# A six-deep order of tasks for the attention scan, routing in groups of four token tiles, and the last expert's rows gathered apart

**Profiler page.** The page is one execution under the profiler, slowest core; times in us unless marked ns, Lnnn a source line. Parts: engine busy times, 40 slices in busy tenths (PEclk is TensorE's granted clock), DMA queues, the critical chain, the costliest instruction groups (busy, mean ns, idle before and its releaser), DMA issues. The chain is left out here.

```text
span 3012.3 us, 107706 instructions
## 1 busy us (share of the span) xinstructions
PE 2732.8 (91%) x43962; PEld 2238.4 (74%) x43962; DVE 2064.4 (69%) x4693; ACT 1490.7 (49%) x4367; POOL 1708.6 (57%) x2484
## 2 busy tenths in 40 slices
PE   4699999999999999999999999999999998359993
PEld 2488888888888888888888888888878886337772
DVE  3578778787878787888878887888777775401112
ACT  2355555555555555555555555555555553101110
POOL 3666666666666666666666666666666662330004
PEclk9799999999999999999999999999999999579996
DMA  2000000000000000000000000000000000212323
GB/s 105 11 10 6 13 6 13 6 13 6 13 6 13 6 13 6 13 6 13 6 13 6 13 6 13 6 13 6 13 6 13 6 6 9 89 70 93 106 73 92
DMA packets 44108, 70.94 MB, mean 24 GB/s; under 512 B 3952, under 2 KB 32752, under 8 KB 42992
## 3 DMA queue, kind: packets, MB, share of 16 engines
q1 hardware_dynamic: 35312, 50.59, 5.2%
q0 software_dynamic: 3072, 8.39, 0.8%
q10 hardware_dynamic: 5248, 5.24, 0.5%
HBM read 47.44 MB, written 16.78 MB: 21 GB/s over the span
## 5 line engine op out<-in xcount | busy, mean ns | idle before, releaser
L629 POOL TENSOR_SCALAR k_p<-k_ss 128x4 f32<-128x4 f32 x64 | 12.3, 193 | 538.9 <-ACT junk L613 538.9
L490 ACT ACTIVATE raw<-bank 128x512 f32<-128x512 f32 x256 | 152.2, 594 | 232.4 <-PE bank L460 232.4
L1058 PE MATMUL bank<-gated,wo_sb 128*128 128x512 f32 x512 | 248.8, 609 | 0.9 <-issue 0.9
L955 ACT ACTIVATE u_sb<-bank,k_g 128x128 f32<-128x128 f32 x512 | 167.8, 367 | 151.9 <-PE bank L984 139.3
L587 POOL TENSOR_TENSOR g_m<-upto,g_hl 128x1024 fp32r<-128x1024 f32 x128 | 240.6, 1899 | 2.5 <-POOL g_hl L581 0.4
L460 PE MATMUL bank<-x_hi,w_hi 128*128 128x512 f32 x512 | 226.8, 443 | 9.5 <-DVE w_lo L440 7.2
L990 DVE SCALAR_TENSOR_TENSOR state<-state,gate,bank 128x128 f32<-128x128 f32 x512 | 158.7, 340 | 106.6 <-PE bank L974 105.3
L965 ACT ACTIVATE o_q<-bank,q_e 128x128 f32<-128x128 f32 x512 | 159.8, 367 | 142.9 <-PE bank L931 142.9
L940 DVE SCALAR_TENSOR_TENSOR resid<-bank,gate,v_n 128x128 f32<-128x128 f32 x512 | 156.9, 344 | 78.4 <-PE bank L922 43.5
L1814 POOL DMA_INDIRECT y_g<-expert_rows,get_u x32 | 30.5, 954 | 310.1 <-DMA expert_rows<-y_sb 300.6
L460 PE MATMUL bank<-x_hi,w_lo 128*128 128x512 f32 x512 | 202.6, 396 | 0.0
(11 more groups left out here) (264 smaller groups left out, 8086.2 us busy)
## 6 DMA issues: line engine op xcount, KB each, us to landing
w_sb<-w SPq DMA_DIRECT2D x16, 1024.0 KB, 8.7
w_sb<-w_heads SPq DMA_DIRECT2D x16, 512.0 KB, 4.0
slot_rows<-oacc SPq DMA_DIRECT2D x5, 1024.0 KB, 8.1
d_sb<-slot_rows SPq DMA_DIRECT2D x8, 640.0 KB, 10.7
expert_rows<-y_sb ACTq DMA_DIRECT2D x8, 640.0 KB, 9.1
w_sb<-w_heads SPq DMA_DIRECT2D x16, 256.0 KB, 3.0
wo_sb<-w_out SPq DMA_DIRECT2D x16, 256.0 KB, 2.6
x_all<-x SPq DMA_DIRECT2D x4, 512.0 KB, 5.2
```

Source lines behind the costliest of these rows:

```text
L955: act.activation(u_sb[:, r, :], scan_cols(r, 1), ACT.Copy, scale=k_g[:, ring(it, 2), c, r:r + 1]).then_inc(s["u_ready"], 1)
L1058: last = pe.matmul(bank[2 + m][:, :], wo_sb[:, r, m * P:(m + 1) * P], gated[:, r, :], start=(r == 0), stop=(r == RV - 1))
```

**Starting point.**

| what | us |
|---|---|
| median of three runs | 3013.61 |
| the profiled execution's own time | 3014.06 |
| span of its profile | 3012.3 |
| PE busy in the span | 2732.8 (91%) |
| DVE, POOL, ACT busy in the span | 2064.4, 1708.6, 1490.7 |
| PE busy of the 160 us from 1000 us on | 155.81 |
| last accumulation of part two ends (DVE) | 2552.24 |
| last PE matmul of the last expert ends | 2962.26 |

**Reference program.**

```python
qkvz = jnp.einsum('bsh,ph->bsp', x, W_qkvz)
ba = jnp.einsum('bsh,ph->bsp', x, W_ba)
mixed = lax.conv_general_dilated(mixed, conv_w, window_strides=(1,), padding=[(KCONV - 1, 0)], ...)
mixed = jax.nn.silu(mixed).transpose(0, 2, 1)
beta = jax.nn.sigmoid(b)
g = -jnp.exp(A_log) * jax.nn.softplus(a + dt_bias)
def step(state, ts):
    q_t, k_t, v_t, g_t, b_t = ts
    state = state * g_t[..., None, None]
    kv_mem = jnp.einsum('bhk,bhkv->bhv', k_t, state)
    delta = b_t[..., None] * (v_t - kv_mem)
    state = state + jnp.einsum('bhk,bhv->bhkv', k_t, delta)
    o_t = jnp.einsum('bhk,bhkv->bhv', q_t, state)
    return (state, o_t)
...
core = core * lax.rsqrt(jnp.mean(core * core, axis=-1, keepdims=True) + EPS)
core = core * (1.0 + norm_w) * jax.nn.silu(z)
attn = jnp.einsum('bsv,hv->bsh', core, W_out)
...
probs = jax.nn.softmax(xr @ Wg, axis=-1)
gate_vals, expert_idx = jax.lax.top_k(probs, K)
...
pos = jnp.sum((jnp.cumsum(oh, axis=0) - 1) * oh, axis=1)
kept = pos < C
...
h = jax.nn.relu(jnp.einsum('ecd,edf->ecf', dispatched, w1))
expert_out = jnp.einsum('ecf,efd->ecd', h, w2)
out = jnp.einsum('ks,ksm->sm', combine_weights, rerouted)
```

**Patch.** All engine loops are written out. The task lists of part two are ordered anew over six iterations. On PE (`-` and `+` lists cut to the triangular inverse and its surroundings):

```diff
 def rounds(eng, n):
-    yield 0
-    with eng.Fori(1, n) as i:
-        yield i
+    yield from range(n)
...
-        if i2:
-            pe_inv(pe, i2, 6)
-            pe_inv(pe, i2, 7)
-        if i3:
-            pe_qs(pe, i3, 3)
-            pe_tr(pe, i3, 3, 0)
-            pe_tr(pe, i3, 3, 1)
-        if i2:
-            pe_inv(pe, i2, 8)
-        if i3:
-            pe_ktu(pe, i3, 3, 0)
-            pe_ktu(pe, i3, 3, 1)
-            pe_au(pe, i3, 3)
-        if i2:
-            pe_inv(pe, i2, 9)
...
+            pe_inv(pe, i3, 6)
+        if i2:
+            pe_decay(pe, i2, 1)
+        if i3:
+            pe_inv(pe, i3, 7)
+        if i4:
+            pe_tr(pe, i4, 3, 0)
+            pe_qs(pe, i4, 3)
+            pe_tr(pe, i4, 3, 1)
+        if i3:
+            pe_inv(pe, i3, 8)
+        if i4:
+            pe_ktu(pe, i4, 3, 0)
+            pe_ktu(pe, i4, 3, 1)
+        if i2:
+            pe_ktrans(pe, i2)
+        if i4:
+            pe_au(pe, i4, 3)
+        if i3:
+            pe_inv(pe, i3, 9)
+        if i4:
+            pe_z(pe, i4, 1, i2)
+            pe_ot(pe, i4, 0)
...
-        for h in range(NK - 1):
-            for k in range(NG, 2 * NG):
-                step(eng, (h, k), (h, k - 1), (h, k - 2), (h, k - 3))
...
+        for n in range(NIT + 5):
+            step(eng, *((0, n - d) if 0 <= n - d < NIT else None for d in range(6)))
```

Part three goes in four groups of four tiles: x is loaded straight into `x1`, the norm is written straight into `xn3`, the copies by ScalarE (`o_tile`) and GpSimd are gone, and a group's slots are known before the next group's:

```diff
+            def positions(b):
...
+                pe.matmul(bank[7][:, cols], before[:, :], oh_sum[:, tiles, :].rearrange("p i e -> p (i e)"), start=True, stop=False)
+                pe.matmul(bank[7][:, cols], ones[:, :], run[:, tiles, :].rearrange("p i e -> p (i e)"), start=False, stop=True).then_inc(s["route_pe"], 1)
...
+            residual(0)
+            residual(1)
+            normed(0)
+            normed(1)
+            routed(0)
+            residual(2)
+            routed(1)
+            normed(2)
+            residual(3)
+            normed(3)
+            routed(2)
+            routed(3)
...
+            scatter(range(0, 2))
+            rstds(2)
+            scatter(range(2, 4))
+            rstds(3)
+            scatter(range(4, NCH))
+            pool.wait_ge(s["got_ready"], 1)
+            pool.wait_ge(s["y_stored"][0], NE // 2 * 16)
+            pool.wait_ge(s["y_stored"][1], (NE // 2 - 1) * 16)
             for i in range(NCH):
...
+                    pool.indirect_dma_start(out=y_g[k][:, i, :], out_offset=None, in_=expert_rows,
+                                            in_offset=bass.IndirectOffsetOnAxis(ap=get_u[:, i, k:k + 1], axis=0)).then_inc(s["gathered"][i], 16)
+            pool.wait_ge(s["scattered"], NCH * TOPK * 16)
+            pool.wait_ge(s["y_stored"][1], NE // 2 * 16)
             for i in range(NCH):
...
+                pool.indirect_dma_start(out=y_last[:, i, :], out_offset=None, in_=last_rows,
+                                        in_offset=bass.IndirectOffsetOnAxis(ap=last_u[:, i:i + 1], axis=0)).then_inc(s["gathered"][i], 16)
```

More of the change, by code:

```diff
@@ L1041, in dve_gate @@
             dve.wait_ge(s["nw_ready"], head(it) + 1)
+        wait(dve, s["z_done"], it, RV, r + 1)
         wait(dve, s["ot_ready"], it, RV, r + 1)
@@ L1087, in pe_step @@
             pe_ks(pe, i3, 0, 1)
+            pe_inv(pe, i3, 10)
             pe_qs(pe, i3, 0)
[L1089 to L1090 removed]
+        if i1:
+            pe_project(pe, i1, 0)
         if i3:
@@ L1100, in pe_step @@
             pe_vtrans(pe, i2, 0)
+        if i4:
+            pe_ot(pe, i4, 1)
         if i3:
@@ L1119, in pe_step @@
             pe_ktu(pe, i3, 1, 1)
+        if i1:
+            pe_project(pe, i1, 1)
         if i4:
@@ L1150, in pe_step, with act_step @@
-        if i2:
-            pe_inv(pe, i2, 5)
+    def act_step(act, i1, i2, i3, i4, i5, i6):
+        if i4:
+            act_oq(act, i4, 0)
+        if i1:
+            act_wsplit(act, i1, 0)
+        if i2:
+            act_raw(act, i2, 0)
+        if i4:
+            act_u(act, i4, 1, 0)
+            act_u(act, i4, 1, 1)
+            act_oq(act, i4, 1)
         if i3:
-            pe_z(pe, i3, 0, i1)
-            pe_ks(pe, i3, 3, 0)
-            pe_ks(pe, i3, 3, 1)
+            act_blk(act, i3)
@@ L1169, in pe_step @@
         if i2:
-            pe_inv(pe, i2, 9)
-        if i3:
-            pe_z(pe, i3, 1, i1)
+            act_raw(act, i2, 3)
+        if i4:
+            act_u(act, i4, 2, 0)
+            act_u(act, i4, 2, 1)
+            act_oq(act, i4, 2)
         if i2:
-            pe_inv(pe, i2, 10)
-    def act_step(act, i1, i2, i3, i4):
+            act_tanh(act, i2, 0)
+        if i5:
+            act_osquares(act, i5, 0)
         if i2:
             act_decay(act, i2, 0)
-        if i1:
-            act_wsplit(act, i1, 0)
-            act_wsplit(act, i1, 1)
+        if i5:
+            act_osquares(act, i5, 1)
+            act_osquares(act, i5, 2)
+            act_osquares(act, i5, 3)
@@ L1182, in act_step @@
+        if i4:
+            act_zsplit(act, i4, 1)
+        if i3:
+            act_zsplit(act, i3, 0)
+        if i2:
+            act_tanh(act, i2, 1)
+        if i4:
+            act_ztanh(act, i4, 0)
         if i2:
             act_decay(act, i2, 1)
+        if i4:
+            act_u(act, i4, 3, 0)
+            act_u(act, i4, 3, 1)
+            act_oq(act, i4, 3)
+        if i3:
+            act_inv8(act, i3)
+        if i1:
+            act_wsplit(act, i1, 2)
+            act_wsplit(act, i1, 3)
@@ L1184, in act_step @@
+        if i2:
+            act_tanh(act, i2, 2)
+            act_tanh(act, i2, 3)
+        if i3:
+            act_inv9(act, i3)
+        if i4:
+            act_ztanh(act, i4, 1)
+        if i2:
             act_ksquares(act, i2)
+        if i3:
+            act_inv10(act, i3)
+        if i2:
+            act_kkeep(act, i2)
         if i3:
@@ L1201, in act_step @@
-        if i3:
-            act_zsplit(act, i3, 0)
+            dve_silu(dve, i3, 3)
+        if i2:
+            dve_wsplit(dve, i2, 3)
+        if i4:
+            dve_state(dve, i4, 0, 0)
+            dve_state(dve, i4, 0, 1)
+        if i3:
+            dve_v(dve, i3, 0)
+        if i4:
+            dve_resid(dve, i4, 1, 0)
+            dve_resid(dve, i4, 1, 1)
+        if i5:
+            dve_gate(dve, i5, 1)
+        if i3:
+            dve_v(dve, i3, 1)
+        if i4:
+            dve_o(dve, i4, 0)
@@ L1203, in act_step @@
+        if i3:
+            dve_qkm(dve, i3)
+            dve_at(dve, i3, 0)
+            dve_at(dve, i3, 1)
+            dve_at(dve, i3, 2)
+            dve_at(dve, i3, 3)
+        if i4:
+            dve_state(dve, i4, 1, 0)
         if i2:
-            act_blk(act, i2)
-        if i1:
-            act_raw(act, i1, 1)
+            dve_conv(dve, i2, 0, 2)
+        if i4:
+            dve_state(dve, i4, 1, 1)
         if i3:
-            act_u(act, i3, 2, 0)
+            dve_inv0(dve, i3)
+            dve_blk(dve, i3)
+            dve_inv1(dve, i3)
@@ L1209, in act_step @@
+        if i4:
+            dve_resid(dve, i4, 2, 0)
+            dve_resid(dve, i4, 2, 1)
+            dve_o(dve, i4, 1)
+            dve_zsplit(dve, i4, 0)
         if i2:
-            act_pw1(act, i2)
+            dve_conv(dve, i2, 0, 3)
+        if i5:
+            dve_acc(dve, i5, 0)
         if i3:
-            act_oq(act, i3, 2)
-            act_zsplit(act, i3, 1)
+            dve_inv2(dve, i3)
         if i2:
-            act_pw2(act, i2)
-        if i1:
-            act_raw(act, i1, 2)
+            dve_conv(dve, i2, 1, 2)
+            dve_conv(dve, i2, 1, 3)
@@ L1236, in act_step @@
[L1236 to L1249, removed]
+            dve_inv3(dve, i3)
         if i1:
             dve_wsplit(dve, i1, 0)
+        if i4:
+            dve_state(dve, i4, 2, 0)
+        if i5:
+            dve_acc(dve, i5, 1)
@@ new lines, in dve_step @@
+        if i3:
+            dve_inv4(dve, i3)
+        if i2:
+            dve_silu(dve, i2, 0)
+        if i4:
+            dve_state(dve, i4, 2, 1)
+            dve_o(dve, i4, 2)
+        if i3:
+            dve_inv5(dve, i3)
+        if i2:
+            dve_conv(dve, i2, 2, 2)
+        if i4:
+            dve_resid(dve, i4, 3, 0)
+            dve_resid(dve, i4, 3, 1)
+        if i3:
+            dve_inv6(dve, i3)
+            dve_inv7(dve, i3)
+        if i2:
+            dve_conv(dve, i2, 2, 3)
+            dve_silu(dve, i2, 1)
@@ L1252, in dve_step @@
+        if i4:
+            dve_zsplit(dve, i4, 1)
+        if i2:
+            dve_conv(dve, i2, 3, 2)
+        if i4:
+            dve_z(dve, i4, 0)
+        if i2:
+            dve_conv(dve, i2, 3, 3)
+        if i4:
+            dve_state(dve, i4, 3, 0)
+        if i1:
+            dve_wsplit(dve, i1, 1)
+            dve_wsplit(dve, i1, 2)
+        if i4:
+            dve_o(dve, i4, 3)
+            dve_state(dve, i4, 3, 1)
         if i3:
             dve_start(dve, i3)
-            dve_resid(dve, i3, 0, 0)
@@ L1333, in dve_step, with pool_step @@
[L1333 to L1348, removed]
+            dve_z(dve, i4, 1)
```

(168 more changed lines are left out.)

410 lines of the change are left out of this document (119 added, 291 removed).

**After the run.** The edit saved 2.4% of the run time.

The median of four runs went from 3013.64 to 2941.61 us, 72.0 us less; the ratio is 0.9758, with a 95% interval of 0.9741 to 0.9775. The span of the profiled execution went from 3012.3 to 2940.0 us.

The account below looks back on a forecast made before the run. The prediction took PE to bound part two and something else each of the other two places changed. Its terms gave 3013.6 - 28 - 43 - 14 = 2928 us, with a range of 2898 to 2960 us.

Parts of the forecast that it names:

- Routing and scatters: Between the last accumulation and the last scatter's landing: routing in groups lets scatters start early, the last landing 43 us earlier.
- Part two: PE's waits for the inverse, about 0.73 us a step, at most 47 us over 64 steps, get filled; 28 us counted.
- The tail: Kernel's end: gathers start when the seventh expert's rows are stored; despite 16 more gathers, it ends 14 us earlier.
- The experts: The experts' matmuls, where PE works without a gap: they were to stay as they were.

**Why the prediction was right on the whole, and 14 us too low.**

The main cause of the 72 us is part three, and in it the scatters. With part three changed alone the kernel took 2962.1 us, 50.9 us less than the 3013.0 us before; and when in the changed kernel the scatters were held until all tiles were routed, it took 2967.0 us instead of 2941.6 us. So 25.4 us, the largest single piece, come from letting the 32 indirect DMAs that scatter the rows start while the later groups are still being routed. The rest of the 42.5 us between the start of part three and the first expert's rows in SBUF, 17 us, is mostly routing that is itself shorter: with the scatters held, the last slots were known 56.7 us after the start of part three, and before the change 72.6 us after it. How much of this the dropped copies give and how much the groups of four, no run separates.

**Routing and scatters: forecast 43 us, measured 42.5 us.** The prediction had the first scatter some 25 us after part two and the last group's scatters behind its routing. The first started 26.9 us after it. That step was right. The last scatters were not held by their routing, though: the last slots were known at 2586.6 us and the last scatter was issued at 2602.0 us, so GpSimd's own pace of 1.27 us (the prediction read it as 1.23 us, dividing 31 intervals by 32), with two norm steps in between, set the end. The routing ended earlier than the forecast needs and the scatters took longer, so the agreement to 0.5 us is in part luck.

**Part two: forecast 28 us, measured 20.8 us, and 4 of those from somewhere else.** This is the term that was mis-sized. The prediction took the 0.73 us that PE waited in each step as what the new order could fill, 47 us in all, and counted 28 us for it, with new waits and a longer filling of the pipeline as the reasons for the discount. New waits did not come: the waits fell from 36.7 us to 2.8 us in 1900 us. But the usual step went from 37.80 to 37.52 us only, because PE's busy time grew, a cost for which the prediction had no term. In those 1900 us it rose from 1856.0 to 1889.4 us; part of that is only that more steps fit in. Taken by the mean steps of 37.83 and 37.59 us, our estimate is 0.43 us more busy time a step (36.95 to 37.38 us), against 0.67 us less waiting. With the old order written out and part three new the kernel took 2956.5 us, so the new order gives 14.9 us. Filling one wait was worth nearly what it showed: with the pair of decay matmuls taken out from between the inverse's stages 6 and 7, the 0.53 us wait came back, the step went to 38.02 us and the kernel to 2968.9 us. Filling has to be the right work, however. When in the old order four matmuls that covered the gap between the inverse's stages 7 and 8 were moved into the wait ahead of stage 7, a wait of the same 0.5 us came up ahead of stage 8, and the kernel took 2956.9 us, no less than before that move. Part of the added busy time is the price of the decay pair's place, 0.67 us instead of 0.48 us for the pair. The rest, 0.2 to 0.3 us a step, is spread over the new neighbours, as two lists of PE's timeline show. First the changed kernel:

```profile
1008.89 1.13 PE L700 MATMUL bank<-q_s,k_s 128*128 128x128 f32 x8
1009.86 0.60 PE L675 MATMUL bank<-ident,v_s 128*128 128x128 f32 x4
...
1011.24 1.16 PE L692 MATMUL bank<-k_s 128*128 128x128 f32 x8
1012.24 0.39 PE L973 MATMUL bank<-u_sb,k_d 128*128 128x128 f32 x2
...
1016.68 0.61 PE L983 MATMUL bank<-u_sb,attn 128*128 128x128 f32 x4
1017.41 0.74 PE L857 MATMUL bank<-blk,blk_t 32*32 32x32 f32 x64
```

then the kernel before:

```profile
1017.94 1.06 PE L701 MATMUL bank<-q_s,k_s 128*128 128x128 f32 x8
1018.83 0.61 PE L984 MATMUL bank<-u_sb,attn 128*128 128x128 f32 x4
1019.28 1.06 PE L693 MATMUL bank<-k_s 128*128 128x128 f32 x8
1020.17 0.39 PE L974 MATMUL bank<-u_sb,k_d 128*128 128x128 f32 x2
...
1022.79 0.61 PE L984 MATMUL bank<-u_sb,attn 128*128 128x128 f32 x4
1023.23 0.61 PE L922 MATMUL bank<-state,k_s 128*128 128x128 f32 x4
...
1025.51 0.61 PE L948 MATMUL bank<-resid,inv_t 128*128 128x128 f32 x4
1026.05 0.75 PE L858 MATMUL bank<-blk,blk_t 32*32 32x32 f32 x64
```

From its start to the next block's, q times k takes 0.97 us instead of 0.89 us, k times k 1.00 us instead of 0.89 us, and the attention's matmuls of the second chunk 0.73 us instead of 0.44 us, 0.12 us of it a small idle stretch ahead of the inverse's first stage (1017.41 - 1016.68 - 0.61). Not all of the last one is new: before the change another block of four stood ahead of that stage and took 0.54 us (1026.05 - 1025.51). What makes PE slower there isn't settled; no run took it apart.

**What the prediction didn't have: the loops.** It gave the written-out loops nothing. The same kernel with the old order took 2962.1 us with loops and 2956.5 us without them, 5.6 us. Most of the gain is in part one, where each of eight rounds waits on the one before: 4.38 us a round became 3.76 us, and the matmuls behind it started 4.3 us earlier. In part two the step stayed at 37.80 us. Without this gain the forecast would have been 19 us too low and not 14.

**The tail: forecast 14 us, measured 9.8 us.** The second term that was mis-sized. The prediction had the first gather 5 us after the seventh expert's last matmul and 48 gathers at one pace, then 6.5 us of landing, combining and storing. The first two are right: the gathers started 4.5 us after it (2868.94 against 2864.40 us), and 48 took 61 us. The last was too short: from the end of the last gather's issue at 2929.9 us to the end it was 10.1 us, and before the change 6.7 us (from 3005.6 us). The views of the DMA show where (queue: packets, MB, share of 16 engines; then issues: count, KB, median us to landing). The last 40 us of the changed kernel:

```profile
q0 software_dynamic: 1198, 3.27, 50.9%
q1 hardware_dynamic: 2304, 2.10, 15.1%
...
out<-o_out SPq DMA_DIRECT2D x16, 128.0 KB, 4.5
...
xn<-last_rows,last_u POOLq DMA_INDIRECT x16, 5.6
```

and the last 50 us of the kernel before:

```profile
q0 software_dynamic: 1536, 4.20, 29.7%
q1 hardware_dynamic: 2304, 2.10, 12.3%
...
out<-o_out SPq DMA_DIRECT2D x16, 128.0 KB, 1.9
...
y_g<-expert_rows,get_u POOLq DMA_INDIRECT x32, 2.8
```

Both the stores and the gathers take about twice as long to land. VectorE then waits for its four output buffers, 5.9 us in four waits at the very end. A tile is now finished per gather and not per two, so an output is stored every 1.6 us instead of every 2.5 us. But more traffic is not what fills the DMA engines: they are busy 0.85 of the time from 2914 to 2930 us at 152 GB/s, and before the change 0.53 (2972 to 3004 us) at 159 GB/s. It is the gathers' packets that take longer. A gathered MB occupied the 16 engines for 6.2 us (50.9% of 40 us for 3.27 MB) instead of 3.5 us, a stored MB for 2.9 us both times. The Trainium skill, DMA: Bandwidth & Descriptors, SWDGE vs HWDGE vs iDMA, says that software and hardware queues feed different queues of one engine, which takes turns between them; that the stores land later although their own packets are no slower agrees with it. Why the gathers' packets are slower stays open. The last expert keeps at most 640 rows, so at least 1408 of the 2048 tokens have no row of it, and fetch its row 0 with a gate of zero. The first of the 16 gathers took 3.3 us to land with no output store issued yet, against 2.8 us for those of the other experts, which speaks for the reads themselves; the closer stores may add to it later on. Neither was tried alone. Without the separate gathers the kernel took 2950.8 us, so the piece is worth 9.2 us as it stands.

**The experts: forecast 0, measured -0.9 us.** PE's first 64 matmuls of the first expert took 20.30 us instead of 19.39 us; the granted clock was 0.72 in the first 10 us of them, and 0.80 before the change, and 1.00 in the 10 us behind. The same matmuls took 19.43 us in the run with the gathers as before, which has the same order up to there, so this varies from execution to execution.

By runs, the pieces are 50.9 us for part three, 5.6 us for the written-out loops and 14.9 us for the new order. Each kernel is compared with the next one, so that they add up to the 71.4 us between the first and the last says nothing about the split; that part three's stretch was as long with the old order as with the new (409.3 and 408.3 us) does.

**What to carry to other kernels.**

A serial step ahead of a long train of fixed-pace DMA issues is worth cutting into groups as soon as the first group's issues can start: the train then hides the routing of the others. A wait in a chain that goes from one engine to another and back goes away when it is filled with work that covered nothing else; here, work taken from the chain's next leg moved the wait there. And the idle time of an engine is an upper bound for what a new order gives: here the usual step gave 0.28 us of the 0.73 us of waits, as the new neighbours cost busy time.

**What the runs showed of the hardware.**

- A hardware loop cost 0.6 us a round in part one, where each round waits on the one before (4.38 against 3.76 us written out), and nothing that can be seen in part two, where a round is four steps, 151 us (a step of 37.80 us either way).
- Two 512-column matmuls between two stages of 32x32 tiles took 0.67 us from their start to the next block's, and 0.48 us among full-size ones.
- Gathers of 128 rows (128 KB) landed in 2.8 us with the DMA engines 0.53 busy, and in 5.6 us with them 0.85 busy, though they moved no more bytes (159 and 152 GB/s); the stores of the other queue went from 1.9 to 4.5 us. Most of the slow gathers' reads were of one row, and whether that is the reason isn't shown.
